# The last batch's second norm in the second layer, tile by tile beside the context products

## What was changed

For the last batch alone VectorE takes each tile through gate, add, statistics and first pass as its context product comes, and finishes the tile before (root, reciprocal, second pass) behind it. ScalarE makes the roots one tile at a time, and the router's copies stand between them. The count of the batch in front stands behind the first context product on TensorE, and its rows behind the first tile on VectorE.

```diff
+    def begin_tile(self, dve, b, i):
+        x = tile_of(self.k.x, b * TB + i)
+        dve.tensor_tensor(x, x, self.delta[:, i, :], ALU.add).then_inc(self.added, 1)
+        dve.wait_ge(self.added, self.count_x(b, i + 1))
+        dve.bn_stats(self.stats[:, i, :], x).then_inc(self.stats_done, 1)
+        dve.wait_ge(self.stats_done, self.count_x(b, i + 1))
+        dve.bn_aggr(self.mean_var[:, i, :], self.stats[:, i, :]).then_inc(self.var_done, 1)
+        self.first_pass(dve, b, i)
+
+    def end_tile(self, dve, b, i):
+        roots = self.before + b - self.early + i + 1
+        dve.wait_ge(self.sd_done, roots)
+        dve.reciprocal(self.rstd[:, i:i + 1], self.sd[:, i:i + 1]).then_inc(self.rstd_done, 1)
+        dve.wait_ge(self.rstd_done, roots)
+        self.second_pass(dve, b, i)
...
                         mm.then_inc(full[i], 1)
+                        if last and i == 0:
+                            route.count(pe, b - 1)
                     if not last:
                         turn_and_score(b + 1)
-                    else:
-                        route.count(pe, b - 1)
                     router.tensor(pe, b)
...
-                    norm2.root(act, b)
                     if not last:
+                        norm2.root(act, b)
                         exponentials(b + 1)
+                        router.scalar(act, b)
                     else:
+                        for i in range(TB - 1):
+                            norm2.root_of(act, b, i)
+                        router.scalar(act, b, (0, 1))
+                        norm2.root_of(act, b, TB - 1)
 
                         act.activation(dummy[:, :], k.eps[:, :], ACT.Exp).then_inc(exp_ready, 1)
-                    router.scalar(act, b)
+                        router.scalar(act, b, (2, 3))
...
+                    if last:
+                        return last_tiles(b, gate)
...
+                def last_tiles(b, gate):
+                    wait_place(b)
+                    norm2.wait_mod(dve, b)
+                    for i in range(TB):
+                        gate((i,))
+                        dve.wait_ge(free[i], turn("ctx", b) + 1)
+                        dve.sem_inc(norm2.delta_ready, 1)
+                        dve.sem_inc(norm2.gated, 1)
+                        norm2.begin_tile(dve, b, i)
+                        if i == 0:
+                            route.rows(dve, b - 1)
+                        else:
+                            norm2.end_tile(dve, b, i - 1)
+                    norm2.end_tile(dve, b, TB - 1)
```

More of the change, by code:

```diff
@@ L867, in center_by_columns, with first_pass, second_pass @@
                            bias=self.bias[:, i:i + 1]).then_inc(self.centered, 1)
+    def first_pass(self, dve, b, i):
+        t = b * TB + i
+        mean = self.k.early_mean[:, t:t + 1] if b < self.early else self.mean_var[:, i, 0:1]
+        if b >= self.early:
+            dve.wait_ge(self.var_done, self.count_x(b, i + 1))
+        dve.scalar_tensor_tensor(out=self.h_tile(b, i), in0=tile_of(self.k.x, t), scalar=mean,
+                                 in1=self.mod[:, 1, :], op0=ALU.subtract, op1=ALU.mult).then_inc(self.scaled, 1)
+    def second_pass(self, dve, b, i):
+        t = b * TB + i
+        rstd = self.k.early_rstd[:, t:t + 1] if b < self.early else self.rstd[:, i:i + 1]
+        dve.wait_ge(self.scaled, self.count(b, i + 1))
+        dve.scalar_tensor_tensor(out=self.h_tile(b, i), in0=self.h_tile(b, i), scalar=rstd, in1=self.mod[:, 2, :],
+                                 op0=ALU.mult, op1=ALU.add).then_inc(self.h_ready, 1)
     def modulate(self, dve, b):
         self.wait_mod(dve, b)
-        early = b < self.early
         for i in range(TB):
[L874 to L880, removed]
+            self.first_pass(dve, b, i)
+        if b >= self.early:
             dve.wait_ge(self.sd_done, self.before + b - self.early + 1)
@@ L884, in modulate, with root_of @@
         for i in range(TB):
[L885 to L889, removed]
+            self.second_pass(dve, b, i)
+    def root_of(self, act, b, i):
+        act.wait_ge(self.var_done, self.count_x(b, i + 1))
+        act.activation(self.sd[:, i:i + 1], self.mean_var[:, i, 1:2], ACT.Sqrt, bias=self.k.eps[:, 0:1]).then_inc(self.sd_done, 1)
+    def begin_tile(self, dve, b, i):
[5 more added lines that the diff above has]
+        dve.bn_aggr(self.mean_var[:, i, :], self.stats[:, i, :]).then_inc(self.var_done, 1)
+        self.first_pass(dve, b, i)
+    def end_tile(self, dve, b, i):
[3 more added lines that the diff above has]
+        dve.wait_ge(self.rstd_done, roots)
+        self.second_pass(dve, b, i)
     def scale(self, pool, b):
@@ L946, in tensor, with scalar @@
         logits_of(TB - 1)
-    def scalar(self, act, b):
-        for i in range(TB):
+    def scalar(self, act, b, tiles=range(TB)):
+        for i in tiles:
             act.wait_ge(self.t_full, self.count(b, i + 1))
@@ L953, in scalar @@
             act.copy(self.h_t[:, i % 2, :, :], self.t_psum[:, i % 2, :, :]).then_inc(self.t_taken, 1)
+        if TB - 1 not in tiles:
+            return
         act.wait_ge(self.tile_routed, self.count(b, TB))
@@ L2220, in body @@
                         norm1.statistics(dve, b + 1)
-                    if not last:
-                        norm1.modulate(dve, b + 1)
+                    norm1.modulate(dve, b + 1)
                     gate((2, 3))
@@ L2230, in body @@
                     norm2.statistics(dve, b)
-                    if b > 0 and not last:
+                    if b > 0:
                         route.choose(dve, b - 1)
                     if b >= 2:
-                        router.wait_h_free(dve, b - 1)
-                        route.wait_scattered(dve, b - 2)
+                        wait_place(b)
                     norm2.modulate(dve, b)
@@ L2239, in body, with wait_place @@
                         route.rows(dve, b - 1)
+                def wait_place(b):
+                    router.wait_h_free(dve, b - 1)
+                    route.wait_scattered(dve, b - 2)
+                def last_tiles(b, gate):
+                    wait_place(b)
+                    norm2.wait_mod(dve, b)
[10 more added lines that the diff above has]
+                    norm2.end_tile(dve, b, TB - 1)
                 for b in range(B):
```

## The computation

```python
h = _layernorm(x, axis=-1) * (1 + ca) + sa
x = x + ga * _L1_attn_ref(h)          # context = softmax(scores) times h
h = _layernorm(x, axis=-1) * (1 + cb) + sb      # the second norm
x = x + gb * _L1_ffn_ref(h, ...)      # router: top 2 of 8 experts
...
router_logits = jnp.einsum('bsh,he->bse', x, Wr)
probs = jax.nn.softmax(router_logits.astype(jnp.float32), axis=-1)
topk_w, topk_idx = jax.lax.top_k(probs, K)
```

## Baseline

| what | time |
|---|---|
| kernel, median of 3 runs (lowest to highest) | 2541.92 us (2536.57 to 2546.46) |
| the profiled execution's own time, and its span | 2538.81 us, 2537.0 us |
| gate multiplies of the second and third context tile begin | 2080.48, 2083.91 us |
| first pass, four tiles (L878) | 2093.99 us, 2.74 us busy |
| root on ScalarE (L852) | 2094.08 us, 0.30 us busy |
| first transposes of the router (L940) | 2097.70 us |
| rows of the batch in front (L1944 to L1955) | 2099.51 to 2101.67 us |
| its eight scatters issued by GpSimd (L1961) | 2102.39 to 2112.39 us |
| the last batch's rows cast for the scatter (L1954) | 2113.89 us |
| its eight scatters issued | 2114.86 to 2124.86 us |

### One profiled run, no edit

The page is one execution under the profiler, slowest core; times in us unless marked ns, Lnnn a source line. Parts: engine busy times, 40 slices in busy tenths (PEclk is TensorE's granted clock), DMA queues, the critical chain, the costliest instruction groups (busy, mean ns, idle before and its releaser), DMA issues. The chain is left out here.

```text
span 2537.0 us, 30692 instructions
## 1 busy us (share of the span) xinstructions
PE 2264.3 (89%) x10175; PEld 1632.6 (64%) x10176; DVE 1184.4 (47%) x1934; ACT 742.2 (29%) x1287; POOL 678.1 (27%) x571
## 2 busy tenths in 40 slices
PE   6996899898999999999999999999969875999970
PEld 4673344346877789897788988878755543566640
DVE  3333688757564443435544343544764862111114
ACT  4222566513222232222323222222323321112211
POOL 0002566644223511112221121212530412000016
PEclk8997899998999999999999999999989886999995
DMA  6537666241253533334333334433725315222125
GB/s 260 200 144 209 158 164 173 56 159 42 103 202 136 203 140 117 127 137 173 147 128 146 151 124 156 152 140 130 259 58 177 108 46 213 100 66 66 63 78 178
DMA packets 115838, 354.58 MB, mean 140 GB/s; under 512 B 9680, under 2 KB 10064, under 8 KB 99280
## 3 DMA queue, kind: packets, MB, share of 16 engines
q1 hardware_dynamic: 92320, 284.64, 33.0%
q0 software_dynamic: 16080, 54.28, 5.9%
q10 hardware_dynamic: 7360, 14.68, 1.5%
HBM read 236.43 MB, written 117.00 MB: 139 GB/s over the span
## 5 line engine op out<-in xcount | busy, mean ns | idle before, releaser
L1272 POOL TENSOR_TENSOR e_w_lo<-e_w_raw,e_w_hi 128x512 fp32r<-128x512 f32 x192 | 263.1, 1371 | 938.0 <-ACT e_w_hi L1489 937.9
L1333 PE MATMUL e_h<-e_x_hi,e_w_hi 128*128 128x512 f32 (+1 forms) x1024 | 365.4, 357 | 29.0 <-DVE e_w_lo L1600 12.9
L1334 PE MATMUL e_h<-e_x_lo,e_w_hi 128*128 128x512 f32 (+1 forms) x1024 | 362.5, 354 | 0.0
L1335 PE MATMUL e_h<-e_x_hi,e_w_lo 128*128 128x512 f32 (+1 forms) x1024 | 362.2, 354 | 0.0
L1610 DVE CAST e_g_hi<-e_g_raw 128x640 fp32r<-128x640 f32 (+1 forms) x192 | 98.6, 514 | 544.2 <-ACT e_g_raw L1481 543.6
L1372 PE MATMUL e_y<-e_w_hi,e_g_hi 128*128 128x512 f32 x832 | 330.1, 397 | 2.8 <-POOL e_w_lo L1272 2.5
L1373 PE MATMUL e_y<-e_w_lo,e_g_hi 128*128 128x512 f32 x832 | 324.7, 390 | 0.0
L1374 PE MATMUL e_y<-e_w_hi,e_g_lo 128*128 128x512 f32 x832 | 324.3, 390 | 0.0
L1481 ACT ACTIVATE e_g_raw<-e_h,e_b_sb 128x512 f32<-128x512 f32 (+1 forms) x256 | 155.8, 608 | 460.2 <-PE e_h L1335 447.4
L1333 PEld LDWEIGHTS e_h<-e_x_hi,e_w_hi 128*128 128x128 f32 x1024 | 195.1, 191 | 61.1 <-issue 18.7
L1489 ACT ACTIVATE e_w_hi<-e_w_raw 128x512 fp32r<-128x512 f32 x192 | 121.3, 632 | 370.3 <-PE e_y L1374 365.0
(11 more groups left out here) (296 smaller groups left out, 3078.6 us busy)
## 6 DMA issues: line engine op xcount, KB each, us to landing
e_w_raw<-in_w SPq DMA_DIRECT2D x96, 1024.0 KB, 6.9
dispatch<-e_bproj SPq DMA_DIRECT2D x8, 4096.0 KB, 18.1
qk_parts<-a_parts SPq DMA_DIRECT2D x16, 1024.0 KB, 4.3
a_stacks<-qk_parts SPq DMA_DIRECT2D x32, 512.0 KB, 8.4
wmod_sb<-in_wmod SPq DMA_DIRECT2D x12, 1024.0 KB, 8.2
e_wgu<-in_wgu SPq DMA_DIRECT2D x8, 1408.0 KB, 17.9
dispatch<-zero_rows POOLq DMA_DIRECT2D x10, 1024.0 KB, 10.5
ctx_t<-dispatch SPq DMA_DIRECT2D x8, 1280.0 KB, 7.2
```

What stands on the lines that cost most here:

```text
L1272: pool.tensor_tensor(w2l[:, c % 2, :], w2_raw[:, c // GROUP % 2, c % GROUP, :], w2h[:, c % 2, :].bitcast(F32), ALU.subtract).then_inc(w2_s ...
L1333: pe.matmul(out, wh[:, c, :], xh[:, c, rows], start=(c == 0), stop=False)
L1334: pe.matmul(out, wh[:, c, :], xl[:, c, rows], start=False, stop=False)
L1335: mm = pe.matmul(out, wl[:, c, :], xh[:, c, rows], start=False, stop=(c == KC - 1))
```

## A guess before measuring

VectorE bounds from 2077.14 us: four tiles of 4.35 and rows of 2.3, then the router's 6.8 from the third tile, bring the logits 5.1 us earlier. 2541.9 - 5.1 gives 2536.8; predicted 2537 us, 2530 to 2543 for 8 in 10.

## Timing with the edit

New time over old: 0.998, so close to no change.

The changed kernel takes 2537.1 us, the median of 20 runs (2530.87 to 2544.45), against 2542.72 us of the kernel before beside it (20 runs, 2536.57 to 2547.65). The ratio is 0.998 with a 95% interval of 0.9971 to 0.9989: 5.6 us less, 0.2%.

The account below looks back on a forecast made before the run.

Parts of the forecast that it names:

- the stretch that was forecast: Last batch, from the first context product's end at 2077.14 us to the logits' copy near 2102.9, 5.1 us earlier.
- VectorE is the limit from the first context product on: Last batch's norm: VectorE bounds from 2077.14 us; four tiles take 17.4 us, the rows of the batch in front about 2.3.
- The router has its first tiles behind it, so only its end counts: Last batch's router: first two tiles already routed; third tile's transposes to the logits' copy take 6.8 us.
- The logits come 5.1 us earlier: End of the last batch's router: the logits' copy comes near 2102.9 us instead of 2107.99, 5.1 us earlier.
- VectorE's time for one tile: Last batch's norm: gate, semaphores, add, statistics, both passes, reciprocal and waits take 4.35 us a tile, 17.4 for four.
- the rows: VectorE in the last batch's norm: the rows of the batch in front take about 2.3 us.
- The gap between gate and add: VectorE in each tile of the last batch's norm: about 0.36 us for semaphores.
- The rest of a tile: VectorE per tile: gate 0.69 and gap aside, add 0.63, statistics 0.62 and 0.10, passes 0.69 each, reciprocal 0.17, waits 0.4.
- The norm's end: VectorE's last tile of the last batch is ready near 2097 us, only 2.6 us earlier.
- The gain reaches the expert stage whole: Behind the router: nothing changes, so the expert stage's first load at 2132.07 us comes 5 us earlier too.
- The earlier scatter of the batch in front gains nothing by itself: GpSimd's scatter of the batch in front: moving it earlier gains nothing, as GpSimd was free before the last scatter.
- The strongest way to the other side: GpSimd's scatter beside the norm slows VectorE's instructions by half: 8 to 10 us, 2546 us; slower by over 0.5% 0.03.

## Afterwards

### Why the prediction was right, and where a size was off

The prediction said 2537 us (2530 to 2543) and gave a change within 0.5% a chance of 0.90; the time is 2537.1 us, 0.2% less. That the whole agrees to 0.1 us is luck: the stretch that was forecast came out 0.93 us shorter, and the interval of the ratio alone is 4.6 us wide. The main cause of the 5.6 us: in the last batch VectorE now norms each tile while TensorE still makes the context products, and the router turns and multiplies the first tiles while VectorE norms the last. With VectorE held until all four products were there, and all else as changed, the expert stage's first load fell from 6.17 us earlier than before to 4.67 us later than before, and the router's logits with it.

**VectorE is the limit from the first context product on.** It held: behind the first tile VectorE never waited for a product again, and its last second pass ended 18.8 us after the first product instead of 22.45.

**The router has its first tiles behind it, so only its end counts.** It held in the main. With the router held back until all four tiles were normed, only 1.68 of the 6.17 us were left. That run also takes away what the kernel before had, where the router began 1.89 us ahead of the norm's end. Against the kernel before, the norm ends 3.65 us earlier, and the logits' copy follows the norm's end by 6.02 us instead of 8.40, which is 2.38 us more of gain. From the third tile's transposes to that copy the prediction took 6.8 us, and 6.82 were measured. It had the first two tiles already routed by then; only the first was. The second tile's logits came behind the third tile's transposes (eight products at 2101.30 us), but so they did in the kernel before (at 2102.08), and the 6.8 us hold them.

**The logits come 5.1 us earlier.** The way was right and the size was off: they came 6.03 us earlier. The mis-sized term is VectorE's time for one tile, put at 4.35 us and measured at 4.13, with the rows put at 2.3 and measured at 2.19. Four times 0.22 and once 0.11 make 0.99 us: the third tile was ready 17.9 us after the first product, where 18.9 was forecast. The gap between gate and add, taken as 0.36 us from the kernel before, is 0.24 us for one tile. There the add waited for VectorE's own count of gated tiles, and in the trace the gap ended with that count; in the changed kernel the add waits for the gate alone, and the gap ends with the gate. The rest of a tile, with its waits, was put at 3.30 us and took 3.20. The norm's end, put 2.6 us earlier, came 3.65 us earlier.

**The gain reaches the expert stage whole.** It held: the copy is 6.03 us earlier, the first load 6.17 us, and the time from that load to the end did not grow (404.93 us before, 404.35 after). The whole times agree with that: they are 5.6 us apart, and the interval of 0.9971 to 0.9989 is 2.8 to 7.4 us.

**The earlier scatter of the batch in front gains nothing by itself.** It held, and more than that: with the count and the rows of the batch in front moved ahead in the kernel before, and nothing else, the first load came 0.44 us later. With the rows put back behind the norm in the changed kernel, the load came another 1.32 us earlier. GpSimd had waited for the last batch's rows before (2.47 us idle ahead of its last scatters), so room on GpSimd was worth nothing, while the rows' 2.19 us now lie on VectorE's chain. By the whole times the changed kernel with the rows put back stands at 0.9966 (0.9951 to 0.9982) of the kernel before, the changed kernel at 0.998 (0.9971 to 0.9989); the intervals overlap, and only the stretch in the trace tells them apart.

**The strongest way to the other side, a scatter that slows VectorE, did not come.** The first tile was normed with no scatter beside it, the later ones with GpSimd issuing one every 1.29 us: the add takes 0.69 us in both, the statistics 0.69, the first pass 0.75. With the rows put back behind the norm no scatter ran beside it at all, and a tile took 4.13 us there too. The Trainium skill ("SBUF — State Buffer", Who interferes with whom) says that a VectorE instruction with two SBUF inputs contends with a GpSimd instruction that reads SBUF; add and passes have two such inputs, and here the trace shows no such cost beside these indirect DMA issues. Whether such an issue reads SBUF, no run shows.

The Trainium skill ("Perfetto Trace Analysis", Optimization Strategy) says that where the most contended engine changes over time, interleaving the regimes may improve performance. The trace agrees: TensorE's stretch and VectorE's stretch stood one behind the other, and laying one beside the other gave the 6.17 us.

### What to carry to other kernels

Where two engines take turns over a batch, count what the later one could do while the earlier one still works. Here that overlap was worth 10.84 us; without it the same program, tile by tile and with the rows in VectorE's chain, was 4.67 us behind the kernel before, and so 6.17 us were gained. They were only whole because the next stage followed by tiles too: with the router held back until the norm was done, 1.68 us were left. Work of an off-path chain should not be slipped into the engine that has just become the path: 2.19 us of rows there cost 1.32 us of the gain. A gain of 0.2% is read in the trace from the event where the change begins to act, as the profiled executions of these six kernels came to that event between 2077.14 and 2088.86 us.

### What was not expected of the hardware

The first two tiles of the router ran at TensorE's full clock, as the windows show (each line: the stretch, its length, busy time and number of instructions of TensorE, its weight loads, VectorE, ScalarE and GpSimd, the granted clock as a share of full speed, the DMA's busy share and GB/s). The kernel before:

```profile
2087.30:2092.50 5.20, 0.40 (x5) 0.26 (x3) 4.64 (x8) 0.00 (x0) 0.00 (x0) 1.00 0.00 0
2092.50:2097.50 5.00, 0.00 (x0) 0.00 (x0) 4.82 (x12) 1.78 (x3) 0.00 (x0) 0.52 0.00 0
2097.50:2108.20 10.70, 10.26 (x48) 9.96 (x48) 3.92 (x13) 2.53 (x5) 4.59 (x5) 0.50 0.24 90
```

The changed kernel:

```profile
2093.00:2097.70 4.70, 1.83 (x16) 1.56 (x14) 4.31 (x8) 1.35 (x3) 3.58 (x4) 1.00 0.52 198
2097.70:2100.30 2.60, 0.03 (x1) 0.00 (x0) 2.46 (x7) 1.56 (x2) 0.99 (x1) 0.60 0.53 200
2100.30:2107.30 7.00, 6.78 (x32) 6.69 (x32) 0.86 (x3) 1.48 (x5) 0.00 (x0) 0.50 0.00 1
```

Before, TensorE had all but stopped when the products were done, and the clock fell from 2.4 to 1.2 GHz (1.00 to 0.50) ahead of the whole router. The Trainium skill ("TensorE: Matmul & The Clock Gate", Part 1) tells of these two levels and of the fall when TensorE is idle; the trace agrees. In the changed kernel the first two tiles ran at 2.4 GHz: their transposes took 0.60 and 0.63 us, and the eight products of the first tile's logits 0.96. With VectorE held until all four context products were there, the same instructions ran at 1.2 GHz (granted clock 0.50 from 2103.3 to 2111.5 us) and took 1.09, 1.08 and 1.71 us. Yet both kernels took 48.76 us from the first gate to the first load. So the higher clock saved nothing here: the tail that counts, from the third tile's transposes on, ran at 1.2 GHz in both and took the same 6.82 us.
